# Similarity orders planned anew with idle products, and the last row in two halves on VectorE

## The diff under test

The orders of the similarity stage are other ones. TensorE's has 16 instead of 21 warming products, and 5, 3 and 4 idle products behind `reduce0`, behind `reduce1` and ahead of `reduce8`; GpSimd's four `mls` come behind all its other steps. In the last group, the last row is multiplied, counted and normalised in two halves of 256 columns, in two banks; VectorE normalises it instead of ScalarE, and one transfer sends it when both halves are done. The residual product of row 3 goes behind the product of row 2, GpSimd waits for `k_ready` before its low parts of v, and VectorE's counting and gathering of the statistics are calls of their own, put in another order.

```diff
--- before.py
+++ after.py
@@ -42,25 +42,25 @@
 
 
 
-SIM_TENSOR = ("warm21 reduce0 reduce1 ml0 expand0 ml1 expand1 ml2 reduce2 ml3 expand2 reduce3 gram0 expand3 reduce4 "
-              "gram1 reduce5 expand4 gram2 expand5 gram3 gram4 reduce6 gram5 expand6 gram6 gram7 reduce7 gram8 gram9 "
-              "gram10 expand7 gram11 reduce8 gram12 expand8 gram13 gram14 gram15 gram16 gram17 gram18 reduce9 gram19 "
-              "gram20 expand9 gram21 gram22 gram23 gram24 gram25 gram26 gram27 gram28 gram29")
-SIM_SCALAR = ("square0 square1 wl0 widen0 wl1 wl2 wl3 widen1 square2 square3 mlhi0 widen2 mlhi1 mlhi2 square4 mlhi3 "
-              "hi1 hi2 widen3 square5 square6.0 hi3 widen4 square6.1 widen5 hi4 square7.0 square7.1 hi5 hi6 hi7 widen6 "
-              "square8.0 square8.1 hi8 hi9 square8.2 hi10 square8.3 widen7 hi11 square9.0 hi12 hi13 widen8 hi14 "
-              "square9.1 hi15 hi16 hi17 square9.2 hi18 square9.3 hi19 hi20 exps hi21 hi22 widen9 vh0 oh0 oh1 oh2 hi23 "
-              "hi24 hi25 gh0 gh1 hi26 oh3 hi27 gh2 vh1 vh2 hi28 hi29 gh3 vh3 hi30 hi31")
-SIM_VECTOR = ("one0 one1 wlow0 invert0 wlow1 wlow2 invert1 scale0 wlow3 one2 scale1 invert2 one3 scale2 invert3 two4 "
-              "one4 lo1 lo2 scale3 two5 invert4 one5 lo3 invert5 scale4 add6.1 lo4 scale5 two6 scale6 one6 lo5 scale7 "
-              "invert6 lo6 add7.1 lo7 two7 scale8 one7 scale9 lo8 scale10 scale11 lo9 invert7 lo10 add8.2 lo11 add8.3 "
-              "two8 scale12 scale13 one8 lo12 lo13 scale14 invert8 scale15 lo14 scale16 lo15 scale17 lo16 lo17 scale18 "
-              "add9.2 scale19 lo18 add9.3 scale20 two9 one9 lo19 lo20 scale21 scale22 lo21 invert9 scale23 ol0 lo22 "
-              "lo23 scale24 scale25 lo24 scale26 ol1 scale27 lo25 scale28 lo26 scale29 lo27 ol2 lo28 scale30 lo29 lo30 "
-              "ol3 scale31 lo31 gates")
+SIM_TENSOR = ("warm16 reduce0 idle5 reduce1 idle3 ml0 expand0 ml1 expand1 ml2 reduce2 reduce3 ml3 expand2 expand3 gram0 reduce4 "
+              "gram1 expand4 gram2 reduce5 gram3 expand5 reduce6 gram4 expand6 gram5 gram6 gram7 gram8 reduce7 gram9 "
+              "gram10 expand7 gram11 idle4 reduce8 gram12 expand8 gram13 gram14 gram15 gram16 gram17 gram18 gram19 "
+              "gram20 reduce9 gram21 expand9 gram22 gram23 gram24 gram25 gram26 gram27 gram28 gram29")
+SIM_SCALAR = ("square0 square1 wl0 wl1 widen0 wl2 wl3 widen1 square2 square3 hi1 widen2 widen3 mlhi0 mlhi1 mlhi2 mlhi3 "
+              "square4 square5 hi2 hi3 widen4 square6.0 square6.1 hi4 widen5 hi5 square7.0 square7.1 widen6 hi6 hi7 "
+              "hi8 square8.0 square8.1 hi9 hi10 square8.2 square8.3 hi11 square9.0 widen7 hi12 hi13 widen8 hi14 "
+              "square9.1 hi15 hi16 exps hi17 hi18 hi19 square9.2 square9.3 hi20 vh0 hi21 hi22 widen9 oh0 oh1 hi23 hi24 "
+              "hi25 hi26 hi27 vh1 vh2 vh3 gh0 oh2 hi28 hi29 gh1 hi30 oh3 gh2 gh3 hi31")
+SIM_VECTOR = ("one0 one1 wlow0 wlow1 invert0 invert1 scale0 wlow2 one2 scale1 wlow3 one3 invert2 invert3 lo1 scale2 "
+              "scale3 two4 one4 two5 invert4 lo2 one5 lo3 scale4 scale5 add6.1 invert5 two6 one6 lo4 lo5 invert6 "
+              "scale6 scale7 scale8 lo6 lo7 lo8 add7.1 two7 scale9 one7 scale10 lo9 scale11 invert7 lo10 add8.2 lo11 "
+              "add8.3 scale12 two8 one8 lo12 scale13 scale14 invert8 lo13 scale15 lo14 scale16 lo15 scale17 scale18 "
+              "lo16 scale19 lo17 scale20 lo18 add9.2 lo19 add9.3 scale21 lo20 two9 scale22 one9 lo21 lo22 invert9 "
+              "scale23 scale24 lo23 lo24 scale25 scale26 lo25 scale27 lo26 scale28 gates lo27 lo28 ol0 scale29 scale30 "
+              "lo29 scale31 lo30 lo31 ol1 ol2 ol3")
 SUMMED_BY_TENSOR = ()
-SIM_POOL = ("mls0 row8.1.0 mls1 row8.1.1 mls2 row8.1.2 row8.1.3 row9.1.0 row9.1.1 row9.1.2 row9.1.3 vl0 gl0 vl1 gl1 "
-            "vl2 gl2 vl3 gl3 mls3")
+SIM_POOL = ("row8.1.0 row8.1.1 row8.1.2 row8.1.3 row9.1.0 row9.1.1 row9.1.2 row9.1.3 vl0 vl1 vl2 vl3 gl0 gl1 gl2 gl3 "
+            "mls0 mls1 mls2 mls3")
@@ -181,6 +181,7 @@
     put("any_bad", [P, 1], I32)
     put("deg", [P, 4, NT])
     put("stats", [P, 2, GROUP, 6])
+    put("half_stats", [P, 2, 6])
     put("moments", [P, 2, GROUP, 2])
     put("sd", [P, 2, GROUP, 3])
     for g in range(GROUPS):
@@ -1131,8 +1132,8 @@
                 + [("spread_g", 0, 0), ("spread_l", 0, 0), ("gram", 1, 0), ("gram", 1, 1), ("v", 0, 1),
                    ("mirror", 1, 0), ("mirror", 1, 1), ("v", 0, 2), ("k_t", 0, 0), ("v", 0, 3),
                    ("spread_g", 1, 0), ("spread_l", 1, 0), ("kv", 0, 0), ("kv", 0, 1), ("v", 1, 0), ("kv", 0, 2),
-                   ("v", 1, 1), ("kv", 0, 3), ("k_t", 1, 0), ("v", 1, 2), ("kv", 1, 0), ("v", 1, 3), ("kv", 1, 1)]
-                + [("h", 1, b) for b in range(FIRST_ON_PE, GROUP)] + [("kv", 1, 2), ("kv", 1, 3)])
+                   ("v", 1, 1), ("kv", 0, 3), ("k_t", 1, 0), ("v", 1, 2), ("kv", 1, 0), ("v", 1, 3), ("kv", 1, 1),
+                   ("h", 1, 2), ("kv", 1, 2), ("h", 1, 3), ("kv", 1, 3)])
 
 
 RING = 4
@@ -1195,7 +1196,13 @@
         def on_pe(g, b):
             return g == LAST and b >= FIRST_ON_PE
 
+        LAST_ROW, HALVES = (LAST, GROUP - 1), (slice(0, N // 2), slice(N // 2, N))
+
         sum_banks = [own_bank(LAST, 0), own_bank(LAST - 1, 0), own_bank(LAST, 1), own_bank(LAST - 1, 1)]
+
+        def half_bank(n):
+
+            return (sum_banks[GROUP - 1], bank_of("v", LAST, 1))[n][:, 0:N // 2]
 
         kinds = ("t_l", "t_g", "v", "kv", "mix", "h_t")
         full = {kind: sem("full_" + kind) for kind in kinds if kind != "mix"} | {"mix": shared["mixed"]}
@@ -1221,6 +1228,7 @@
         gauss_ready = sem("gauss_ready")
         masked_g_ready, masked_l_ready = sem("masked_g_ready"), sem("masked_l_ready")
         k_gauss_ready, k_ready = sem("k_gauss_ready"), sem("k_ready")
+        half_full, last_row_ready = sem("half_full"), sem("last_row_ready")
         kt_ready, kt_hi_ready, kt_split = sem("kt_ready"), sem("kt_hi_ready"), sem("kt_split")
         row_step = sem("row_step")
         NORM, ROW = 2, 9
@@ -1246,7 +1254,10 @@
                 sp.dma_start(x_sb[:, b, :], x[GROUP + b]).then_inc(xb_in[b], 16)
             for g in range(GROUPS):
                 for b in range(GROUP):
-                    sp.wait_ge(o_ready, rows(g, b))
+                    if (g, b) == LAST_ROW:
+                        sp.wait_ge(last_row_ready, 2)
+                    else:
+                        sp.wait_ge(o_ready, rows(g, b))
                     sp.dma_start(out[g * GROUP + b], o_sb[:, b, :]).then_inc(o_free[b], 16)
             for b in range(GROUP):
                 sp.wait_ge(o_free[b], 16 * GROUPS)
@@ -1371,6 +1382,12 @@
                     if b >= 2:
                         pe.wait_ge(read["kv"], rows(g, b) - 2)
                     bank = own_bank(g, b % 2)
+                if (g, b) == LAST_ROW:
+                    for n, cols in enumerate(HALVES):
+                        split_product(half_bank(n), (kt_hi[:, b, :], kt_lo[:, b, :]),
+                                      (v_parts[g][0][:, b, cols], v_parts[g][1][:, b, cols]), False, True
+                                      ).then_inc(half_full, 1)
+                    return
                 split_product(bank[:], (kt_hi[:, b, :], kt_lo[:, b, :]),
                               (v_parts[g][0][:, b, :], v_parts[g][1][:, b, :]), not on_pe(g, b), True
                               ).then_inc(full["kv"], 1)
@@ -1384,6 +1401,12 @@
             def add_h(g, b):
 
                 wait_for_sum_bank(b)
+                if (g, b) == LAST_ROW:
+
+                    pe.wait_ge(last_v_split, 2)
+                    for n, cols in enumerate(HALVES):
+                        nc.tensor.matmul(half_bank(n), c["ident"][:], h[g][:, b, cols], start=True, stop=False)
+                    return
                 nc.tensor.matmul(sum_banks[b][:], c["ident"][:], h[g][:, b, :], start=True, stop=False)
 
             work = {"mix": mix, "h_t": h_transpose, "t_l": t_product("l"), "t_g": t_product("g"),
@@ -1525,16 +1548,15 @@
             normalise(1, 0, 1)
             deviation(1, 0, 3)
             normalise(1, 0, 2)
+            deviation(1, 1, 0)
             normalise(1, 0, 3)
             v_high(1, 3)
-            deviation(1, 1, 0)
             normalise(1, 1, 0)
             deviation(1, 1, 1)
             normalise(1, 1, 1)
             deviation(1, 1, 2)
             deviation(1, 1, 3)
             normalise(1, 1, 2)
-            normalise(1, 1, 3)
 
         @block.gpsimd
         def _(pool):
@@ -1551,6 +1573,7 @@
                 pool.wait_ge(kern_l_ready, g + 1)
                 nc.gpsimd.tensor_tensor(masked[g]["l"][:], kern(g, "l"), every_mask, ALU.mult
                                         ).then_inc(masked_l_ready, 1)
+            pool.wait_ge(k_ready, GROUPS)
             for b in range(GROUP - 1):
                 last_v_low(b)
 
@@ -1594,6 +1617,10 @@
                 nc.vector.tensor_tensor(y2[:, b, :], kv_bank[:], h[g][:, b, :], ALU.add).then_inc(read["kv"], 1)
 
```

(56 more changed lines are left out.)

## The program it belongs to

```python
x = _layernorm(x + _L0_gnn_ref(x, adj, L0_gnn_bias), axis=-1)
x = _layernorm(x + _L1_gnn_ref(x, adj, L1_gnn_W_lang, L1_gnn_W_grav, L1_gnn_W_V, L1_gnn_W_O, ...), axis=-1)

# layer 0: a graph over the 512 columns, from all 64 rows of x (64, 128, 512)
x_norm = xn / jnp.maximum(jnp.linalg.norm(xn, axis=-1, keepdims=True), 1e-12)     # xn: (512, 64, 128)
mean_sim = jnp.einsum('nbl,mbl->nm', x_norm, x_norm) / B
A = the 153 largest of each row of mean_sim, without itself; An = dinv[:, None] * A * dinv[None, :]
out = jnp.einsum('sd,sbl->dbl', An, jnp.einsum('nbl,lo->nbo', xn, weight)) + bias

# layer 1: two causal kernels between the 128 positions of each of the 64 rows
zn = normalised h @ W_lang.T;  A_l = relu(zn @ zn.T) * not_eye
A_g = exp(-|z_g - z_g'|^2 / (2 * sigma^2)) * not_eye,  z_g = h @ W_grav.T
K = w_l * row_stochastic(A_l * mask) + (1 - w_l) * row_stochastic(A_g * mask)
out = (K @ (h @ W_V.T)) @ W_O.T
```

## Baseline

| | |
|---|---|
| median of 3 runs | 285.94 us (285.61 to 286.03) |
| profiled execution | 286.68 us |
| its span, slowest of 8 cores | 284.7 us (279.7 to 284.7) |
| granted TensorE clock, means of the cores | 0.970 to 0.983 |
| TensorE busy / weight load | 264.9 us (93%) / 227.1 us (80%) |
| VectorE / ScalarE / GpSimd busy | 220.3 us (77%) / 157.1 us (55%) / 66.9 us (23%) |

### One profiled run, no edit

How to read it: one execution, slowest core, us unless ns; L and a number is a source line. 1 busy time by engine, 2 the same in 40 slices (tenths; PEclk the granted TensorE clock), 3 DMA queues, 4 the chain that set the end, 5 groups by cost and what they waited for, 6 DMA issues and landing times.

```text
span 284.7 us, 4074 instructions; the slowest of 8 cores (279.7 to 284.7 us)
## 1 busy us (share of the span) xinstructions
PE 264.9 (93%) x1493; PEld 227.1 (80%) x1493; DVE 220.3 (77%) x373; ACT 157.1 (55%) x253; POOL 66.9 (23%) x77
## 2 busy tenths in 40 slices
PE   8699999999599999999599999999999999999990
PEld 3599999878488788888578999887888988988670
DVE  1365999989989998999469986369897174797983
ACT  3447995692277476571249963205457233837574
POOL 5001000690046001279202468000000020211310
PEclk9879999999889999999799999999999999999997
DMA  6999997270467440040000000005000000000123
GB/s 155 346 261 294 276 345 237 62 245 0 147 157 283 161 147 2 0 147 2 0 1 0 3 1 3 0 5 142 3 0 0 2 0 0 2 0 1 40 111 147
DMA packets 10246, 26.56 MB, mean 93 GB/s; under 512 B 1392, under 2 KB 1520, under 8 KB 10224
## 3 DMA queue, kind: packets, MB, share of 16 engines
q1 hardware_dynamic: 10224, 26.29, 29.5%
HBM read 24.18 MB, written 2.10 MB: 92 GB/s over the span
## 4 chain that ended last, share of the span: by engine, by line
PE 46%; DVE 27%; issue 9%; POOL 7%; ACT 5%; DMA 3%; ACTq 0%; SPq 0%; DVEq 0%
PE bank L813 7%; PE bank L1269 6%; PE bank L1267 6%; PE bank L1268 6%; POOL sq L482 6%; DVE xn L547 6%; DVE xn_lo L553 6%; PE bank L607 4%; DMA raw_l<-in_L_gnn_W_lang 3%; DVE sq L512 3%; PE bank L803 3%; PE bank L652 2%; DVE stats L1605 2%; ACT sq L418 2%; DVE o_lo L563 1%
## 5 line engine op out<-in xcount | busy, mean ns | idle before, releaser
L652 PE MATMUL bank<-xn_lo,xn_hi 128*128 128x512 f32 x248 | 93.7, 409 | 4.0 <-DVE xn_lo L553 3.8
L659 PE MATMUL bank<-xn_hi 128*128 128x256 f32 x248 | 70.7, 285 | 0.0
L652 PEld LDWEIGHTS bank<-xn_lo,xn_hi 128*128 128x128 f32 x248 | 47.9, 193 | 13.0 <-DVE xn_lo L553 5.1
L435 ACT ACTIVATE xn_hi<-xn 128x1024 fp32r<-128x1024 f32 x31 | 32.5, 1059 | 32.7 <-DVE xn L547 32.5
L659 PEld LDWEIGHTS bank<-xn_hi 128*128 128x128 f32 x248 | 47.9, 193 | 2.8
L553 DVE TENSOR_TENSOR xn_lo<-xn,xn_hi 128x1024 fp32r<-128x1024 f32 x31 | 41.9, 1362 | 2.0 <-ACT xn_hi L435 2.0
L547 DVE TENSOR_TENSOR xn<-x_ring,bank 128x1024 f32<-128x1024 f32 x32 | 38.5, 1214 | 3.9 <-PE bank L638 3.7
L418 ACT ACTIVATE sq<-x_ring 128x2048 f32<-128x2048 f32 (+1 forms) x18 | 30.6, 1723 | 4.7 <-DMA x_ring<-in_x 4.7
L482 POOL TENSOR_TENSOR sq<-sq 128x512 f32<-128x512 f32 x8 | 17.0, 2141 | 45.5 <-ACT sq L418 45.5
L656 PE MATMUL bank<-xn_hi 128*128 128x256 f32 x62 | 17.9, 289 | 0.0
L1630 DVE TENSOR_TENSOR t_lo<-bank,t_hi 128x512 fp32r<-128x512 f32 x16 | 10.6, 680 | 7.0 <-ACT t_hi L1423 7.0
(11 more groups left out here) (254 smaller groups left out, 633.7 us busy)
## 6 DMA issues: line engine op xcount, KB each, us to landing
x_ring<-in_x SPq DMA_DIRECT2D x32, 512.0 KB, 11.0
x_sb<-in_x_own SPq DMA_DIRECT2D x8, 256.0 KB, 5.9
out<-raw_o SPq DMA_DIRECT2D x8, 256.0 KB, 2.1
raw_l<-in_L_gnn_W_lang SPq DMA_DIRECT2D x4, 256.0 KB, 9.2
raw_v<-in_L_gnn_W_V SPq DMA_DIRECT2D x1, 1024.0 KB, 10.5
raw_o<-in_L_gnn_W_O SPq DMA_DIRECT2D x1, 1024.0 KB, 12.5
raw_g<-in_L_gnn_W_grav SPq DMA_DIRECT2D x1, 1024.0 KB, 5.4
x_next<-in_x_own SPq DMA_DIRECT2D x4, 256.0 KB, 3.5
```

Of the source, the lines that this page charges most:

```text
L435: nc.scalar.activation(xn_hi[:, s, :, :], xn[:, s, :, :], ACT.Copy).then_inc(hi_ready, 1)
L652: nc.tensor.matmul(banks[t][:], left, xn_lo[:, s, j, :], start=first and (t > 0 or DIRECT == 0), stop=last_row and t > 0, skip_group_check ...
L659: return nc.tensor.matmul(hh(banks, t).rearrange("p (m n) -> p m n", n=P), left, blocks[:, a:b + 1:b - a, :], start=False, stop=last_row, ...
```

## On the chip

Faster: a run takes 1.7% less time than it did.

The kernel after took 280.99 us (median of 4 runs, 280.69 to 281.38) against 285.99 us (285.61 to 286.33): ratio 0.9826, 95% interval 0.9808 to 0.9844, 5.0 us faster. The forecast was 282.5 us, 279.6 to 286.0.

What follows compares the result with a forecast made beforehand. In the similarity stage VectorE and TensorE were taken as both nearly full, with VectorE leading. The terms summed as 285.9 - 1.7 - 1.0 - 0.7 = 282.5 us, range 279.6 to 286.0.

Steps and rivals of the forecast that it cites:

- The end of the similarity stage: Last low parts: three W_O parts moved behind the last one and scaling 31 ahead of low part 30 save 1.7 us.
- The clock and GpSimd before that: Start and chunk 8: idle products keep the clock longer, GpSimd's sums are no longer held up; 0.5 us each, 1.0 us.
- The step on chunk 8: Similarity stage: GpSimd's sums of chunk 8 are no longer held up by W_lang parts, 0.5 us less.
- The rival: Similarity stage: another TensorE gap, half clock behind it, if GpSimd's late work slows VectorE's last operations; about 288 us; slower: 0.13.
- The tail: Last rows: VectorE normalises row 3 in halves beside ScalarE's row 2, 0.5 us; counting during multiplication, 0.2 us; together 0.7 us.

## Afterwards

### Why the prediction was right in sum and wrong in its parts

Main cause. The kernel is 5.0 us faster (285.99 to 280.99 us) mainly because the new orders of the similarity stage keep TensorE from standing still and its clock from falling: in 60 to 84 us it is busy for 23.0 to 23.1 us on every core instead of 20.1 to 20.7 (22.3 to 22.6 without the idle products), and its gap at the end of the stage is 1.2 us instead of 2.9 to 3.1. The changes in the layers bring the smaller part. With the orders alone it took 282.24 us, with the layers' changes alone 284.04 us. So about 4 us come from the orders and 2 us from the layers, less an overlap inside the intervals. Within the orders, one thing at a time was put back into the kernel after, so these costs are those of the new surroundings and do not add up to 4 us: GpSimd's old order costs 2.3 us (283.30 us), VectorE's old end of the stage costs 8 us (289.18 us), and leaving out the idle products costs 1.2 us by the medians (282.23 us), which the intervals do not clear of zero. What the rest of the new orders of ScalarE and VectorE is worth was not tried by itself, save for one step of ScalarE, which costs time and is told below.

That the sum came out within 1.5 us is in part luck. Gains larger than forecast and a loss that the sum did not have nearly cancelled: with one ScalarE step moved back, the same kernel took 275.49 us, below the range of 279.6 to 286.0.

The end of the similarity stage, forecast at 1.7 us less. The mechanism was right: the parts of W_O behind the last low part, and the last scaling ahead of the low part before it. TensorE's gap shrank by just that, from 2.9 to 1.2 us, and the clock behind it no longer fell to 0.50. What the clock gives back came on top and was not in the term: 1.36 us in the stretch behind the last low part (49.63 to 48.27 us); cores of one and the same kernel show 48.3 us at clock 1.00 and 49.6 to 49.8 us at 0.91. The Trainium skill, "TensorE: Matmul & The Clock Gate", "What's actually happening", says that the throttled clock is the default and that activity releases it; the trace agrees in the main: behind gaps of about 3 us the slowest core before fell towards half speed (granted 0.59 in 76 to 78 us and 0.50 in 138 to 140 us), behind that of 1.2 us no core did. With VectorE's old end put back into the kernel after, three parts of W_O meet GpSimd's late work, the gap is 7.1 us, and the clock falls behind it on all eight cores; that is why it costs 8 us. But the gap of 2.9 us did not always bring the fall: one of eight cores of the kernel before, and two of eight with the layers' changes alone, kept 1.00 behind it.

The clock and GpSimd before that, forecast at 1.0 us less: 0.5 us for the idle products, 0.5 us for sums of chunk 8 that GpSimd no longer holds up. Leaving out the idle products cost 1.2 us by the medians, but the intervals do not exclude zero. The step on chunk 8 was undersized, and its reason, that VectorE and the transfers bound what follows, so that an earlier chunk 8 is worth little, does not hold. With GpSimd's old order put back, VectorE's last sum of the chunk came 2.2 us later and the last low part of x 2.2 us later too (medians of the eight cores, 69.4 for 67.2 and 134.8 for 132.6 us), so the delay went through, and the time rose by 2.3 us. Of these, 1.06 us belong to the end of the stage (49.33 for 48.27 us behind the last low part, where VectorE's parts of W_O and GpSimd's late parts now run side by side), which leaves some 1.2 us for chunk 8, an estimate by subtraction. There was a hint of it before: GpSimd's sum line took 6% of the chain of waits, though GpSimd was busy 23% of the span, and VectorE waited 1.25 us for one of its sums.

The rival, one more gap on TensorE with the half clock behind it, came true and was hidden by the gains. It was given 3 us and 1.8 us and put down to GpSimd's late work (its total of about 288 us is not what these terms add up to: 287.3 us from the forecast, 290.0 us from the time before). The gap is there (87.4 to 90.4 us on the slowest core, then clock 0.50 until 96 us), but its cause is another: the exponentials of the gate now stand before high part 17 and wait 5.6 us for log_sigma, whose transfer was issued behind all loads of x; on the eight cores the wait is 1.2 to 5.6 us. With that step alone moved back by four high parts the kernel took 275.49 us, 5.5 us less than the kernel after. The prediction did not ask of each step that moved forward when its operand arrives.

The tail, forecast at 0.7 us less, gave 1.35 us, and the layers ahead of it 0.74 us that were not in the sum. The forecast took the statistics of the last row to start right behind its product, which was misread: in the kernel before they started 1.00 us behind it (279.19 for 278.19 us). Two halves on VectorE beside ScalarE's row saved 0.25 us from the gathering of the statistics on (2.20 to 1.95 us, where 0.5 us had been forecast): VectorE's two halves take 0.99 us and start 0.36 us behind ScalarE's row. The larger part, 1.1 us, is that the statistics of the last row end 0.58 us behind the last product instead of 1.69 us: VectorE had reached row 3 that late because it was still counting and gathering row 2. The new order of its calls and the earlier product of row 2 let it arrive before the product ends; of that the prediction had 0.2 us.

Of the 0.74 us, 0.6 come from before the last transposed kernel matrix. In the kernel before, a step of VectorE on 128x4 numbers took 1.23 us while GpSimd's low part of v ran beside it (VectorE's and GpSimd's timeline, core 1; 1.23 or 1.24 us on all eight cores):

```profile
263.80 1.29 POOL L1543 TENSOR_TENSOR ml_lo<-y,ml_hi 128x512 fp32r<-128x512 f32 x1 [2.28 <-ACT ml_hi L1439]
263.88 1.23 DVE L1712 TENSOR_SCALAR row_l<-row_l 128x4 f32<-128x4 f32 x1
```

In the kernel after GpSimd waits for the finished kernel matrices, and the same step is short (core 2; 0.17 us on all eight cores):

```profile
259.87 0.17 DVE L1762 TENSOR_SCALAR row_l<-row_l 128x4 f32<-128x4 f32 x1
```

That takes 1.06 us off the chain; 0.47 us are given back one step later, where ScalarE normalises a row before it copies the transposed matrix (product to copy 0.69, now 1.16 us). That GpSimd's new wait does it was not tried alone; the rows of both kernels point to it.

### What to carry to other kernels

When two engines are both nearly full, look in the chain of waits for a third that is seldom busy: here GpSimd's side work of 3 us among its sums, with the order of its later parts, cost 2.3 us of the whole. A step moved forward in an engine's order takes its operands' arrival with it: compare the time of issue and landing of each of its transfers with the new place, above all of small ones that are issued behind all large loads. And a gap on TensorE has two prices, its length and often the half clock behind it, so a gap that is only shortened may win more than the time it loses.

### What the runs showed of the hardware

A VectorE step on 128x4 numbers ended 0.02 us behind GpSimd's instruction, having lasted 1.23 us instead of 0.17 us. In the kernel after, a step on 128x1 numbers took 0.98 us (core 2, 267.48 us) and also ended 0.02 us behind GpSimd's. The Trainium skill, "SBUF — State Buffer", "SBUF: two separate sides", calls the port pair that VectorE and GpSimd share an exclusive lock, held for a whole instruction, for a VectorE operation in a 2-port mode or with two SBUF inputs; these rows agree, also for an operand of four columns. VectorE's low part of W_O shows the same at a larger size: 0.68 us beside an idle GpSimd (kernel after, 126.83 us), and 1.78 us at 132.19 us in the kernel before, where GpSimd worked from 131.15 to 133.42 us.

A transfer of log_sigma to 128 partitions landed 8.3 us behind its issue (78.05 to 86.38 us) on the slowest core, and 3.9 to 7.0 us behind it on the other seven cores of the same execution. The DMA share of the slowest core was only 0.25 and 0.39 in 80 to 84 us, while the transfer was under way, and 0.94 to 1.05 in 84 to 90 us; what held the transfer is not shown.
